# Embedding stage of a transformer kernel: one normalisation less, three gather buffers, late halvings in two groups, and a split input written ahead

### What is the reference?

```python
emb = word_e + seg_e + posi_e + modal_e + delay_e + age_e + npi_e      # (8, 512, 192)
h = _layer_norm(emb, ln_gamma, ln_beta, 1e-12)
# attention input: _layernorm(h) without weights, and in the attention
mu = jnp.mean(x, axis=-1, keepdims=True)
var = jnp.mean((x - mu) ** 2, axis=-1, keepdims=True)
xn = (x - mu) * jax.lax.rsqrt(var + 1e-5) * gamma + beta
thr = jnp.quantile(jnp.abs(xn), sparsity, axis=-1, keepdims=True)      # _sparsify
xs = jnp.where(jnp.abs(xn) >= thr, xn, 0.0)
qkv = jnp.einsum('bnd,ed->bne', xs, _ternary(w_qkv))                    # 12 heads of 64
```

### Which lines change?

It does the following.

- The two normalisations of the attention input become one (`input_stats`): the variance is multiplied by 1 + LN_EPS and LN_EPS squared is added. The addition of beta moves from DVE to POOL (`add_offset`).
- The gathered rows have three buffers in place of two, and POOL's order of reciprocal roots and gathers is changed. Parts of the work on a batch move one round of the loop later, which has ten rounds in place of nine.
- The 24 late tiles are halved in two groups of twelve; DVE counts 7 tiles of each group and ACT 5. Before, DVE counted 4, 4 and 5 and ACT 4, 4 and 3.
- ACT and DVE of the embedding stage write `xh` and `xl`, scaled, and both are stored and loaded. The sparse attention stage has no split on POOL any more.
- The addition that makes `mid` signals by itself, in both stages.
- The two weights of the attention are loaded earlier in the embedding stage.
- In the sparse attention stage `shifts(j + 1)` is issued ahead of `store(b - 1)`.

```diff
                 def load(b):
-                    if b >= 1:
-                        sp.wait_ge(s_xs, 6 * b)
-                    sp.dma_start(xT[:], xT_d[b]).then_inc(s_x, 16)
+                    u = b % 2
+                    if b >= 2:
+                        sp.wait_ge(s_k, NPAIR * (b - 1))
+                        sp.wait_ge(s_v, 8 * (b - 1))
+                    for to, x_d in ((xh, xh_d), (xl, xl_d)):
+                        sp.dma_start(to[:, u].bitcast(F32), x_d[b]).then_inc(s_x[u], 16)
...
                 for j in range(NJ):
                     b, n = divmod(j, NPAIR)
+                    if j + 1 < NJ:
+                        shifts(j + 1)
                     if n == 1 and b >= 1:
                         store(b - 1)
-                    if j + 1 < NJ:
-                        shifts(j + 1)
...
-                def split_x(b, step):
-
-                    u = b % 2
...
-                    if kind == "scale":
-                        pool.tensor_scalar(xT[:, k], xT[:, k], scale[0:KP], None, ALU.mult).then_inc(s_xs, 1)
...
-                        pool.wait_ge(s_xs, 6 * b + 2 * k + 1)
-                        pool.tensor_copy(xh[:, u, k], xT[:, k]).then_inc(s_xs, 1)
-                    else:
-                        pool.wait_ge(s_xs, 6 * b + 2 * k + 2)
-                        pool.tensor_tensor(xl[:, u, k], xT[:, k], xh[:, u, k].bitcast(F32), ALU.subtract).then_inc(s_xs, 1)
...
-                STEPS = {(0, 0): ("scale", 0), (1, 0): ("scale", 1), (1, 2): ("low", 0), (2, 0): ("low", 1)}
...
-                        if (n, g) in STEPS and 1 <= b < B - 1:
-                            split_x(b + 1, STEPS[n, g])
                     if i < SPLITS - 1:
-                        c.link(pool.tensor_tensor(mid[:, u], lo[:, u], then[:, u], ALU.add))
-                        pool.sem_inc(s_mid, 1)
+                        pool.tensor_tensor(mid[:, u], lo[:, u], then[:, u], ALU.add).then_inc(s_mid, 1)
...
+    NG3 = 3
     GT = 2 * TB
-    NGR = NT // GT
-    DVE_SHARE = [1, 4, 4, 5]
+    STARTS = (0, GT, 5 * TB, NT)
+    NGR = len(STARTS) - 1
+    DVE_SHARE = [1, 7, 7]
     with ExitStack() as ctx:
         st = Stage(nc, ctx, "emb")
...
+        g = st.sb("g", [P, NG3, NTAB, TB, D])
...
         def step_at(b, k):
-            n = 4 * (b - 2) + k - 2
+            n = 4 * (b - 3) + k - 3
             return n if 0 <= n < SPLITS else None
...
                     sp.dma_start(taus[32 * k:32 * (k + 1), :], A[name].rearrange("b (t p) -> (b t) p", p=P)).then_inc(s_tau, 16)
+                sp.dma_start(wq[:], A["L0_attn_w_qkv"].rearrange("p k n -> p (k n)")).then_inc(s_w, 16)
+                sp.dma_start(wo[:], A["L0_attn_w_out"].rearrange("p k n -> p (k n)")).then_inc(s_w, 16)
...
-                    sp.wait_ge(s_xT, b + 1)
-                    sp.dma_start(xT_d[b], xT[:, b % 2]).then_inc(s_out[b % 2], 16)
-                sp.wait_ge(s_wout, 48)
+                    sp.wait_ge(s_xh, b + 1)
+                    sp.dma_start(xh_d[b], xh[:, b % 2].bitcast(F32)).then_inc(s_out[b % 2], 16)
+                    sp.wait_ge(s_xl, b + 1)
+                    sp.dma_start(xl_d[b], xl[:, b % 2].bitcast(F32)).then_inc(s_out[b % 2], 16)
...
                 def gathers(b, first, last):
-                    if first == 0 and b >= 2:
-                        pool.wait_ge(s_e, b - 1)
+                    if first == 0 and b >= NG3:
+                        pool.wait_ge(s_e, b - NG3 + 1)
...
                 def reciprocal_root(b, norm):
-                    n = 3 * b + norm + 1
-                    pool.wait_ge(s_var, n)
+                    pool.wait_ge(s_var[norm], b + 1)
                     c.link(pool.tensor_tensor(rstd[:, norm], veps[:, norm], mhalf[:], ALU.pow))
-                    pool.tensor_tensor(nmr[:, norm], nmean[:, norm], rstd[:, norm], ALU.mult).then_inc(s_rstd, 1)
+                    pool.tensor_tensor(nmr[:, norm], nmean[:, norm], rstd[:, norm], ALU.mult).then_inc(s_rstd[norm], 1)
+
+                def add_offset(b):
+                    x = y[:, b * TB:(b + 1) * TB]
+                    pool.wait_ge(s_gain, b + 1)
+                    pool.tensor_tensor(x, x, bcast(gba[:, 1:2, :], [P, TB, D]), ALU.add).then_inc(s_in, 1)
...
                     if i < SPLITS - 1:
-                        c.link(pool.tensor_tensor(mid[:, at], lo[:, at], wide[:, at], ALU.add))
-                    pool.sem_inc(s_mid[k], 1)
+                        pool.tensor_tensor(mid[:, at], lo[:, at], wide[:, at], ALU.add).then_inc(s_mid[k], 1)
+                    else:
...
                 pool.wait_ge(s_rows, 1)
                 gathers(0, 0, NTAB * TB)
                 gathers(1, 0, NTAB * TB)
                 c.link(pool.memset(lo[:, GT:NT], 0.0))
-                for b in range(B):
-                    for n in range(3):
-                        reciprocal_root(b, n)
-                        if b + 2 < B:
-                            gathers(b + 2, TB * n, TB * n + TB)
+                for b in range(B + 1):
+                    if b < B:
+                        reciprocal_root(b, 0)
+                    if b + 2 < B:
+                        gathers(b + 2, 0, TB)
+                    if b >= 1:
+                        reciprocal_root(b - 1, 1)
+                    if b + 2 < B:
+                        gathers(b + 2, TB, 2 * TB)
+                    if b >= 1:
+                        add_offset(b - 1)
+                    if b + 2 < B:
+                        gathers(b + 2, 2 * TB, NTAB * TB)
                 pool.wait_ge(s_kept, 1)
...
-                def stats_of(b, norm, x, eps):
-                    norm_stats(dve, c, x, stats[:, norm], mv[:, norm], eps, veps[:, norm]).then_inc(s_dve, 1)
-                    c.n += 1
+                def stats_of(b, norm, x, gain, eps):
+                    for t in range(TB):
+                        c.mark(dve.bn_stats(stats[:, norm, t, :], x[:, t, :]))
+                    c.wait()
+                    for t in range(TB):
+                        c.mark(dve.bn_aggr(mv[:, norm, t, :], stats[:, norm, t, :]))
+                    c.wait()
+                    c.mark(dve.tensor_scalar(veps[:, norm], mv[:, norm, :, 1], gain, eps, ALU.mult, ALU.add))
                     c.link(dve.tensor_scalar(nmean[:, norm], mv[:, norm, :, 0], -1.0, None, ALU.mult))
-                    dve.sem_inc(s_var, 1)
+                    dve.sem_inc(s_var[norm], 1)
+
+                def embedding_stats(b):
+                    dve.wait_ge(s_e, b + 1)
+                    stats_of(b, 0, ps_e[:, b % 2, :, 0:D], 1.0, 1e-12)
+
+                def input_stats(b):
+
+                    stats_of(b, 1, h[:, b % 2], 1.0 + LN_EPS, LN_EPS * LN_EPS)
                 def finish_embedding(b):
                     hb = h[:, b % 2]
-                    dve.wait_ge(s_ap, 3 * b + 1)
+                    dve.wait_ge(s_ap[0], b + 1)
                     c.link(dve.tensor_tensor(hb, hb, bcast(gbe[:, 0:1, :], [P, TB, D]), ALU.mult))
                     c.link(dve.tensor_tensor(hb, hb, bcast(gbe[:, 1:2, :], [P, TB, D]), ALU.add))
                     dve.sem_inc(s_h, 1)
-                    stats_of(b, 1, hb, 1e-5)
-
-                def finish_input(b):
+
+                def apply_gain(b):
+                    x = y[:, b * TB:(b + 1) * TB]
+                    dve.wait_ge(s_ap[1], b + 1)
+                    dve.tensor_tensor(x, x, bcast(gba[:, 0:1, :], [P, TB, D]), ALU.mult).then_inc(s_gain, 1)
+
+                def largest(b):
                     at = slice(b * TB, (b + 1) * TB)
-                    x = y[:, at]
-                    dve.wait_ge(s_ap, 3 * b + 3)
-                    c.link(dve.tensor_tensor(x, x, bcast(gba[:, 0:1, :], [P, TB, D]), ALU.mult))
-                    c.link(dve.tensor_tensor(x, x, bcast(gba[:, 1:2, :], [P, TB, D]), ALU.add))
-                    dve.sem_inc(s_kept, 1)
-                    dve.tensor_reduce(smax[:, at], x, AX.X, ALU.max, apply_absolute_value=True).then_inc(s_y, 1)
+                    dve.wait_ge(s_in, b + 1)
+                    dve.tensor_reduce(smax[:, at], y[:, at], AX.X, ALU.max, apply_absolute_value=True).then_inc(s_y, 1)
...
+                def low(b):
+
+                    dve.wait_ge(s_xh, b + 1)
+                    dve.scalar_tensor_tensor(xl[:, b % 2], ps_t[0:KP, b % 2], sc[0:KP, 0, 0:1], xh[:, b % 2].bitcast(F32),
+                                             ALU.mult, ALU.subtract).then_inc(s_xl, 1)
...
                     def chunk(k):
                         if step_at(b, k) is not None:
...
+                        embedding_stats(b)
                     if b + 1 < B:
                         reduce_range(b + 1)
-                    if b < B:
-                        dve.wait_ge(s_e, b + 1)
-                        stats_of(b, 0, ps_e[:, b % 2, :, 0:D], 1e-12)
                     chunk(0)
+                    if 1 <= b <= B:
+                        input_stats(b - 1)
                     if b + 2 < B:
                         arguments(b + 2)
...
```

(97 more changed lines are left out.)

36 lines of the change are left out of this document (11 added, 25 removed).

### What did one profiled run look like?

The page is one execution under the profiler, slowest core; times in us unless marked ns, Lnnn a source line. Parts: engine busy times, 40 slices in busy tenths (PEclk is TensorE's granted clock), DMA queues, the critical chain, the costliest instruction groups (busy, mean ns, idle before and its releaser), DMA issues. The chain is left out here.

```text
span 4272.7 us, 54990 instructions
## 1 busy us (share of the span) xinstructions
PE 3322.9 (78%) x18066; PEld 2468.9 (58%) x18066; DVE 2438.2 (57%) x5550; ACT 1783.2 (42%) x3621; POOL 1993.9 (47%) x2873
## 2 busy tenths in 40 slices
PE   4530698888884369987999799999977765976994
PEld 3420454444442358876888455555547665976894
DVE  5778357777777674444444566666652385336221
ACT  3688357777787523211221233333312221431221
POOL 6547357777766314321221355555532154555223
PEclk7555799999997688777999899999988865985997
DMA  4200100000000330003400100000025202751543
GB/s 103 53 27 2 45 20 20 20 20 20 20 16 16 111 106 15 13 12 84 127 23 19 32 14 18 14 14 13 8 59 147 86 26 72 232 152 45 160 133 93
DMA packets 293673, 235.58 MB, mean 55 GB/s; under 512 B 134920, under 2 KB 256540, under 8 KB 292828
## 3 DMA queue, kind: packets, MB, share of 16 engines
q1 hardware_dynamic: 242978, 180.95, 15.5%
q10 hardware_dynamic: 39664, 29.10, 2.3%
q0 software_dynamic: 10752, 22.03, 1.9%
HBM read 156.82 MB, written 74.76 MB: 54 GB/s over the span
## 5 line engine op out<-in xcount | busy, mean ns | idle before, releaser
L597 ACT ACTIVATE l0a_junk<-l0a_ax,l0a_mid 128x768 bf16<-128x768 f32 x424 | 392.9, 928 | 153.4 <-POOLq L334 130.1
L1157 ACT ACTIVATE l2a_prob<-l2a_ps_s 128x512 f32<-128x512 f32 x384 | 208.7, 595 | 412.4 <-PE l2a_ps_s L1046 412.4
L713 DVE TENSOR_SCALAR_CACHE_REDUCE l0a_junk<-l0a_ax,l0a_mid 128x768 bf16<-128x768 f32 x344 | 335.3, 1008 | 62.6 <-POOLq L334 59.2
L938 POOL TENSOR_TENSOR l2a_total<-l2a_total,l2a_prob 128x512 f32<-128x512 f32 x192 | 241.0, 1280 | 144.6 <-ACT l2a_prob L1157 144.4
L1204 DVE TENSOR_REDUCE l2a_nmax<-l2a_ps_m 128x1 fp32r<-128x512 f32 x384 | 243.5, 676 | 88.4 <-PE l2a_ps_m L1025 87.2
L680 DVE TENSOR_REDUCE l0a_nmax<-l0a_ps_m 128x2 fp32r<-128x1024 f32 x192 | 234.5, 1221 | 77.0 <-PE l0a_ps_m L453 75.8
L485 PE MATMUL l0a_ps_o<-l0a_prob,l0a_v 128*64 128x512 f32 x768 | 217.6, 646 | 41.1 <-ACT l0a_outT L585 40.8
L308 POOL TENSOR_TENSOR l0a_total<-l0a_total,l0a_prob 128x1024 f32<-128x1024 f32 x96 | 227.8, 2373 | 15.0 <-ACT l0a_prob L578 14.4
L578 ACT ACTIVATE l0a_prob<-l0a_ps_s 128x1024 f32<-128x1024 f32 x192 | 194.0, 1010 | 82.7 <-PE l0a_ps_s L474 82.4
L938 POOL TENSOR_TENSOR l2a_total<-l2a_prob 128x512 f32<-128x512 f32 x96 | 120.9, 1281 | 219.2 <-ACT l2a_prob L1157 219.2
L1058 PE MATMUL l2a_ps_o<-l2a_prob,l2a_v 128*64 128x512 f32 x768 | 206.5, 617 | 1.3 <-DVE l2a_att L1220 1.0
(11 more groups left out here) (724 smaller groups left out, 9711.9 us busy)
## 6 DMA issues: line engine op xcount, KB each, us to landing
l3m_w<-in_L_attn_W_dram SPq DMA_DIRECT2D x24, 576.0 KB, 4.0
d_l0a_att<-l0a_o SPq DMA_DIRECT2D x8, 1536.0 KB, 5.7
l0o_a<-d_l0a_att SPq DMA_DIRECT2D x7, 1536.0 KB, 7.4
l3m_w<-in_L_attn_W_dram SPq DMA_DIRECT2D x24, 384.0 KB, 4.5
l3m_w<-in_L_attn_W_dram SPq DMA_DIRECT2D x48, 192.0 KB, 5.1
l4m_w<-in_L_ffn_wo_dram SPq DMA_DIRECT2D x16, 576.0 KB, 3.9
l0a_shift<-l0a_nmax SPq DMA_DIRECT2D x384, 0.5 KB, 2.0
d_l_xs<-l1f_zeros ACTq DMA_DIRECT2D x1, 6144.0 KB, 22.0
```

Source lines behind the costliest of these rows:

```text
L597: return act.activation(junk[:, t], ax[:, b % 2, t, :], ACT.Sign, bias=mid[:, b % 2, t:t + 1], scale=-1.0, accum_out=cnt[:, b % 2, t:t + 1])
L713: return dve.tensor_scalar(junk[:, t], ax[:, b % 2, t, :], mid[:, b % 2, t:t + 1], None, ALU.is_ge, ALU.add, accum_out=cnt[:, b % 2, t:t + 1])
L938: pool.tensor_tensor(to, pr[:, 0, :] if k == 1 else to, pr[:, k, :], ALU.add).then_inc(s_sum, 1)
L1157: act.activation(prob[:, j % 2, head, t, :], ps_s[:, head], ACT.Exp).then_inc(s_p, 1)
```

### What were the times without the change?

| | before |
|---|---|
| median of three runs | 4280.1 us (4266.81 to 4294.15) |
| profiled execution, its own time | 4274.51 us |
| span of the profile | 4272.7 us |
| busy: PE / DVE / ACT / POOL | 78% / 57% / 42% / 47% |
| first matmul of the sparse attention stage | 452.6 us after the start |
| ACT busy in each 40 us from 280 to 400 us | 37.03 / 36.71 / 36.79 us |
| DVE busy in the same | 33.12 / 33.19 / 33.10 us |
| POOL busy in the same | 22.28 / 30.10 / 29.86 us |
| PE busy from 120 to 160 and from 200 to 240 us | 25.72 / 21.63 us |

### What was expected?

It took POOL to pace the late halvings and, with two groups, DVE; TensorE to be the busier engine in sparse attention. 17 + 20 - 4 + 8 = 41 us gave 4239 us, between 4205 and 4270.

### What happened to the run time?

New time over old: 0.9851, so faster.

| | before | after |
|---|---|---|
| median | 4281.05 us (4266.81 to 4294.15, 4 runs) | 4211.09 us (4199.71 to 4227.88, 4 runs) |
| ratio | | 0.9851, 95% interval 0.9827 to 0.9876 |
| profiled execution, its own time | 4274.51 us | 4206.79 us |
| span | 4272.7 us | 4204.7 us |
| TensorE ends its last sum of the batch loop | 253.4 us | 254.2 us |

The kernel is 1.5% faster. The table says where: the embedding stage ends later, not earlier, and nearly all of the gain arises in the attention stage.

A forecast was written before the change was run, and what follows sets the result against it.

The forecast's parts named there:

- four terms: Whole kernel: late halvings 17 us, batch loop 20 us, end of embedding stage minus 4 us, sparse attention stage 8 us.
- The loop over batches: Embedding stage: two roots per batch in place of three and an earlier gather cut POOL's and TensorE's waits; 20 us gained.
- the attention stage: Sparse attention: six splits leave POOL's order and shifts no longer queue behind the 1.5 MB store; 8 us gained.
- TensorE is the busier engine there, so most of that is hidden: Sparse attention stage: most of the saving from removed splits and earlier shifts stays hidden behind TensorE; 8 us taken.
- The late halvings: Embedding stage: two groups let DVE pace a round at 4.85 us, where POOL took 5.56; 24 rounds, 17 us gained.
- in front of gathered rows: Batch loop of the embedding stage: TensorE's 62.2 us of waiting was taken as waiting for gathered rows.
- these lone steps: End of the batch loop: seven lone halving steps of about 5 us, named among causes of a slower result, about 4300 us.
- The end of the stage: End of the embedding stage: twice as much is stored and the next stage waits for two loads; 4 us lost.

### Why was the prediction right in its direction and wrong in its parts?

The change made the kernel 1.5% faster: 4281.05 to 4211.09 us, ratio 0.9851 (0.9827 to 0.9876). The prediction said 4239 us, between 4205 and 4270. "Faster" was forecast, and the time lies in the range, near its lower edge. That it lies there is in part luck. Of the four terms only one had its size. The loop over batches was forecast 37 us too well and the attention stage 57 us too poorly, and these two errors partly cancelled.

**The main cause lies in the attention stage, where POOL and SP each held up a loop that the prediction took for TensorE's.** The stretch from the third to the 47th of the stage's 48 pairs of heads went from 786.0 to 721.0 us, 65 us less, where 8 us were forecast. The failed step was "TensorE is the busier engine there, so most of that is hidden". TensorE is the busier one, as the stretch from 760 to 1060 us shows, in the kernel before and then after (us of the stretch, busy us and instructions of each engine, granted clock, DMA share, GB/s):

```profile
760.00:1060.00 300.00, 260.54 (x1437) 147.29 (x1435) 230.45 (x386) 234.96 (x431) 224.71 (x463) 0.94 0.09 21
```

```profile
760.00:1060.00 300.00, 278.98 (x1602) 159.44 (x1602) 254.96 (x427) 259.42 (x478) 223.73 (x495) 0.99 0.11 25
```

Its columns are PE (matmul), PEld (weight load), DVE, ACT and POOL. But the order decides: POOL adds the probabilities, does a step of the halving that finds the threshold (from the counts so far it makes the next `mid`), and only then lets ACT count; in ACT's order its next exponentials stand behind the count; TensorE waits for them. Three parts of the change shorten that chain, and the runs price them:

- The addition that makes `mid` signals by itself, and POOL no longer waits for its own result. That is 0.23 us per halving on an engine without slack; alone in the kernel before it brought an undisturbed pair from 17.23 to 16.68 us, the stretch to 769.8 us (16 us less) and the kernel to 4256.43 us. 36 pairs x 0.53 us are 19 us. The runs agree: the stretch took 770.8 us in the kernel before with the new order of shifts and store, and 751.7 us in the kernel after with the split put back, 19.1 us less, and of the named parts only the signal lies between those two. The prediction had no term for it at all.
- POOL's split of the next batch's input into a high and a low part is gone. Work of its size put back alone in the kernel after cost 31 us in the stretch and 35 us by the medians (4246.57 us): in batches 2 to 6, 5.8 of the 6.9 us of work per batch in the mean.
- The shifts, small DMAs that TensorE's scores wait for, are issued ahead of the 1.5 MB store of the finished batch. Behind it they landed so late that TensorE waited up to 4.7 us for them, seven times. This alone in the kernel before gave 15 us in the stretch (kernel 4260.26 us); taken back alone in the kernel after, it cost 31 us (4242.66 us). The two numbers differ because split and late shifts hit the same pairs: with the split still there, half of this gain stays hidden.

15 for the order, then 19 for the signal, then 31 for the split make the 65 us; in another order of removal the parts have other sizes.

The granted clock moved too, from 0.94 to 0.99 in the two rows above (1.00 is 2.4 GHz throughout, 0.50 is 1.2 GHz), but it is not what paced the pairs. Undisturbed pairs stood at 1.00 in both kernels, and still went from 17.2 to 16.7 us. The third pair of a batch, which held a part of the split, took 19.5 us whether its clock was 1.00 or 0.86. In the kernel after, four pairs stood at 0.90 to 0.92 and took 17.3 in place of 16.7 us. The pairs with late shifts, in which TensorE had waited, fell to 0.82 to 0.89; how much of their 20 to 21.5 us the clock adds to the wait was not separated.

The Trainium skill's page "Perfetto Trace Analysis" (Identifying the Most-Contended Engine) picks the engine with the most occupancy as the one to work on, and for TensorE it judges the headroom by the busy share of weight loads, among other things, and not by that of matmuls. For TensorE this agrees with the case: weight loads were busy 147.3 of the 300 us, 49%, and TensorE was not the limit although its matmuls stood at 87%. For the others it would not lead to POOL, since ACT (235.0 of the 300 us) and DVE (230.5) were busier than POOL (224.7), and yet 5.8 of 6.9 us of POOL work per batch showed up in the time; here the measurement decides. The advice of its section "Optimization Strategy", to take the gaps of an engine and ask which signal ended them, names POOL. These are ACT's longest waits before, 600 to 1300 us (total us, times, longest us):

```profile
ACT l0a_junk L597 <- POOLq L334: 118.0, 103, 3.6
ACT l0a_prob L578 <- PE l0a_ps_s L474: 19.7, 24, 7.2
```

The Trainium skill's page "DMA: Bandwidth & Descriptors" (Queues, rings and completion order) says that the DMAs issued by SP share one row of rings, in which descriptors are consumed in order. The trace agrees in so far as eight shifts of 0.5 KB, the first issued 0.5 us after the store, let TensorE wait 4.73 us, while no such wait was left in the stretch from 600 to 1300 us once they went ahead of the store.

**The late halvings: 17 us forecast, 17 us measured, but the sum left out one of two causes.** From the opening of the last group to DVE's last count it is 133.7 us before and 116.6 us after. The prediction rightly saw that POOL paced them (1.85 us a group, three groups a round) and held two groups in place of three to be the cure. It had no term for the `mid` addition that signals by itself, which acts here as well. With three groups again in the new kernel POOL needs 1.61 us a group, and the same stretch takes 118.2 us: 15.5 us are there with three groups, and two groups add 1.6 us. The two are not a sum, though. DVE's seven counts take 2.34 us a group after the change, more than POOL's 1.85 us of before, so two groups alone would probably have reached nearly the same pace (an estimate from these two numbers; it was not run). Either change by itself brings a round close to DVE's pace, and the other then has little left to give.

**The loop over batches: 20 us gained was forecast; nothing was gained, and 17 us were lost behind it.** The failed step was reading TensorE's 62.2 us of waiting as a wait "in front of gathered rows". That row names no releaser but "issue". The last sum of the loop ends at 254.2 us where it ended at 253.4 us: the third buffer and the missing normalisation brought no time. In both kernels TensorE was waiting for the one-hot tile, which DVE makes behind statistics, the range reduction, a halving and the arguments. It started 0.1 to 0.2 us after that tile in each of the last seven batches, as here in the kernel before:

```profile
151.46 0.47 DVE L1722 TENSOR_SCALAR emb_oh<-emb_small,emb_which 48x512 f32<-48x512 f32 x1
152.03 1.94 PE L1864 MATMUL emb_ps_e<-emb_g,emb_ident 128*128 128x192 f32 x5 [11.16 <-issue]
```

The new order even made this wait longer. The second batch starts 7.4 us earlier than before (60.0 against 67.4 us), but from there on a batch starts every 29.5 us in place of 28.0. The code shows why this may be: the second statistics now stand ahead of the one-hot tile, 2.0 us in the timeline, and the range reduction stands behind the wait for TensorE's sum, where it stood ahead of it. No run took these two apart. With the one-hot tile made first in DVE's round, the new kernel took 4175.72 us, 35 us less, and only then did TensorE wait for gathered rows, 48.4 us. The early halvings also begin a round later now, so seven in place of two of them stand alone at the end, 4.1 us or more each, with POOL's opening of the late ones at 304.8 in place of 287.9 us. The prediction had named these lone steps, but as the way in which the time might come out slower and not as a term of the sum.

**The end of the stage: 4 us lost were forecast, 8 us measured.** The first matmul of the attention moved from 452.6 to 461.1 us, with the late halvings ending at the same time in both. 7.2 us of it lie before the next stage's first instruction. The trace suggests why, and no run tested it: a second tile per batch is made by DVE (1.28 us) and stored, and ACT waits for that store before it writes the next (the group after the change, 0 to 460 us):

```profile
L1958 ACT ACTIVATE emb_xh<-emb_ps_t,emb_sc 96x1024 fp32r<-96x1024 f32 x8 | 8.8, 1106 | 13.4 <-DMA d_l0a_xl<-emb_xl 8.9 <-PE emb_ps_t L1901 4.5
```

The sum of the parts is 17 - 17 - 8 + 65 = 57 us, and the span fell by 68.0 us. 4 us more arise between the 47th pair and the stage behind the attention (1455.0 to 1393.5 us). The last 6.5 us lie behind it, in stages that the change does not touch. They need no cause of their own: in eight profiles (the kernel before, the kernel after and six kernels with one edit each) that same code took between 2810.6 us (granted clock 0.871) and 2836.0 us (0.861), and 2817.7 us (0.868) before and 2811.2 us (0.870) after lie well inside that.

### What carries over to other kernels?

Where an engine's operations follow one another without a gap and others wait for it, every wait for its own result and every separate signal is paid in full, however small: look at the 0.2 us gaps inside the chain before changing buffers or groups. Judge a stage by the loop that closes, not by the busiest engine, and put a small transfer that somebody waits for ahead of a large one in the same queue. Where "issue" stands behind a long wait of TensorE, look up every condition of that instruction in the code and find the one that ends just before it starts.

### What did the runs show of the hardware?

- On POOL, an addition that signals by itself and is not waited for makes the next operation start 0.17 us after the addition's start, where the wait and the separate signal made it 0.40 us.
- A shift of 0.5 KB landed in 2.0 us in the median of both kernels. Eight of them behind a 1.5 MB store on the same queue took 6.63 us to issue, against 4.98 us ahead of it; the longest landing was 5.5 us in the kernel before and 3.1 us after.
- Removing two hold-ups of the same place did not add up: the same seven DMA stalls cost 15 us or 31 us, as the split on POOL was there or not.
- Code that no edit touched took 2810.6 to 2836.0 us in eight profiles; the shortest time had the highest granted clock (0.871) and the longest the lowest (0.861). A few microseconds between two profiles of whole kernels are therefore best read from the stage that was edited.
